# Recurrence readout: halves added on GpSimd, two steps summed at once on VectorE, scaled r and negated v moved to VectorE

## What was changed

GpSimd's product goes into one of two buffers, and a second GpSimd instruction adds the two halves of each row of 8, which leaves 4 numbers for every sum, in a ring of four steps. VectorE sums two steps of them at once, after every even step. VectorE also scales r, a span of steps at a time, and multiplies v by its negated norm factor straight into the ring, four steps at a time; the norm's last product covers k alone in return. `state` of the step waits for GpSimd's product of the step before by a semaphore of its own.

```diff
-STEPS = 6
+STEPS = 5
+HALVES = 4
+R_AT = (None, 8, 44)
...
+        def scale_v(lo, hi):
+            return nrm[:, 8 * lo:8 * hi].rearrange("p (t h) -> p t h", h=8)[:, :, Q4:].unsqueeze(3).broadcast_to(
+                [128, hi - lo, Q4, D])
...
-                pool.wait_ge(normed, 1)
-                minus_v(0)
-                scale_r(0)
-                minus_v(1)
                 for t in range(1, T + 1):
-                    pool.wait_ge(recur, STEPS * t + 2 - (t == T))
-                    if t % 4 == 1:
-                        pool.wait_ge(r_scaled, t // 4 + 1)
+                    pool.wait_ge(recur, STEPS * t + (3 if t < T else 1))
+                    pool.wait_ge(r_scaled, span_of(t - 1) + 1)
+                    if t > 2:
+                        pool.wait_ge(half_ready, t - 2)
                     nc.gpsimd.tensor_tensor(
-                        rprod.rearrange("p (h i j) -> p h i j", h=4, i=D),
+                        rprods[t % 2].rearrange("p (h i j) -> p h i j", h=4, i=D),
                         state[t % 2].rearrange("p (h i j) -> p h i j", h=4, i=D),
                         rkv[:, t - 1, 0:32].rearrange("p (h d) -> p h d", d=D).unsqueeze(2).broadcast_to(
                             [128, 4, D, D]), ALU.mult).then_inc(rprod_ready, 1)
-                    if t % 4 == 0 and 8 <= t + 4 < T:
-                        minus_v(t // 4 + 1)
-                    if t % 4 == 2 and t + 2 < T:
-                        scale_r((t + 2) // 4)
+                    pool.wait_ge(rprod_ready, t)
+                    if t > HALVES:
+                        pool.wait_ge(read_done, (t - HALVES + 1) // 2)
+                    rp = rprods[t % 2].rearrange("p (n j) -> p n j", j=D)
+                    nc.gpsimd.tensor_tensor(half[:, (t - 1) % HALVES, :, :], rp[:, :, 0:D // 2], rp[:, :, D // 2:D],
+                                            ALU.add).then_inc(half_ready, 1)
...
-                link(V.tensor_tensor(nv2, nv2, root_eta[:].unsqueeze(1).broadcast_to([128, 2 * n, Q4]), ALU.mult))
+                    eta4 = root_eta[:].unsqueeze(1).broadcast_to([128, n, Q4])
+                    link(V.tensor_tensor(nv8[:, :, 0:Q4], nv8[:, :, 0:Q4], eta4, ALU.mult))
+                    link(V.scalar_tensor_tensor(nv8[:, :, Q4:], nv8[:, :, Q4:], -1.0, eta4, ALU.mult, ALU.mult))
...
-                kv = rkv[:, lo:hi, 32:96].rearrange("p t (h d) -> p t h d", d=D)
-                V.tensor_tensor(kv, kv, nv8.unsqueeze(3).broadcast_to([128, n, 8, D]), ALU.mult).then_inc(normed, 1)
+                m = 8 if general else Q4
+                kv = rkv[:, lo:hi, 32:32 + D * m].rearrange("p t (h d) -> p t h d", d=D)
+                V.tensor_tensor(kv, kv, nv8[:, :, 0:m].unsqueeze(3).broadcast_to([128, n, m, D]), ALU.mult).then_inc(normed, 1)
...
                 def read_out(t):
-                    dve.wait_ge(rprod_ready, t)
-                    V.tensor_reduce(wkv[:, t, :].rearrange("p (h d) -> p h d", d=D),
-                                    rprod.rearrange("p (h i j) -> p h i j", h=4, i=D), AX.X, ALU.add
-                                    ).then_inc(recur, 1)
+                    dve.wait_ge(half_ready, t)
+                    r = (t - 2) % HALVES
+                    V.tensor_reduce(wkv[:, t - 1:t + 1, :], half[:, r:r + 2, :, :], AX.X, ALU.add).then_inc(read_done, 1)
+
+                def scale_r(k):
+                    lo, hi = ROWS[k]
+                    dve.wait_ge(turned, FIRST[k] + 3 * (SPANS[k][1] - SPANS[k][0]))
+                    r4 = rkv[:, lo:hi, 0:32].rearrange("p t (h d) -> p t h d", d=D)
+                    V.tensor_tensor(r4, r4, pw[:, lo + 1:hi + 1, :].unsqueeze(3).broadcast_to([128, hi - lo, Q4, D]),
+                                    ALU.mult).then_inc(r_scaled, 1)
+
+                def minus_v(m):
+                    dve.wait_ge(normed, span_of(min(4 * m + 4, T - 1)) + 1)
+                    V.tensor_tensor(prods[:, 4 * (m % 2):4 * (m % 2) + 4, :, D].rearrange("p t (h d) -> p t h d", d=D),
+                                    rkv[:, 4 * m + 1:4 * m + 5, 64:96].rearrange("p t (h d) -> p t h d", d=D),
+                                    scale_v(4 * m + 1, 4 * m + 5), ALU.mult).then_inc(minus_v_set, 1)
...
                     dve.wait_ge(recur, base + 2)
+                    if t > 1:
+                        dve.wait_ge(rprod_ready, t - 1)
                     V.tensor_tensor(state[1 - u][:, :], state[u][:, :], upd, ALU.subtract).then_inc(recur, 1)
+                    if t % 4 == 0 and t + 4 < T:
+                        minus_v(t // 4 + 1)
                     dve.wait_ge(minus_v_set, t // 4 + 1)
                     dve.wait_ge(recur, base + 3)
                     V.tensor_reduce(err, p[:, :, :, :], AX.X, ALU.add).then_inc(recur, 1)
-                    if t:
+                    if t and t % 2 == 0:
                         read_out(t)
```

More of the change, by code:

```diff
@@ L75, with span_of @@
 ORDER = (*range(KEEP, B), *range(KEEP))
+def span_of(t):
+    return next(k for k, (_, hi) in enumerate(ROWS) if t < hi)
 def plan():
@@ L254, in build @@
         pwi = view(carve((T + 1) * Q4), (T + 1) * Q4).rearrange("p (t h) -> p t h", h=Q4)
-        nrm = view(carve(T * 8), T * 8)
+        nrm = view(carve((T + 1) * 8), (T + 1) * 8)
+        free = S + KT * H * VW
+        half = x1_all[:, free:free + HALVES * 128].rearrange("p (r n j) -> p r n j", r=HALVES, j=D // 2)
+        rprods = [rprod, x1_all[:, free + HALVES * 128:free + HALVES * 128 + 256]]
         fk = view(carve((T - CW * SPANS[-1][0]) * Q4), (T - CW * SPANS[-1][0]) * Q4)
@@ L316, in build @@
         rprod_ready = sem("rprod_ready")
+        half_ready = sem("half_ready")
+        read_done = sem("read_done")
         r_scaled = sem("r_scaled")
@@ L1025, in _ @@
             with pool.If(may_clip):
-                pool.sem_inc(rprod_ready, T)
+                pool.sem_inc(half_ready, T)
             with pool.Else():
[L1028 to L1040, removed]
-                pool.wait_ge(normed, 1)
-                minus_v(0)
-                scale_r(0)
-                minus_v(1)
                 for t in range(1, T + 1):
-                    pool.wait_ge(recur, STEPS * t + 2 - (t == T))
-                    if t % 4 == 1:
-                        pool.wait_ge(r_scaled, t // 4 + 1)
+                    pool.wait_ge(recur, STEPS * t + (3 if t < T else 1))
+                    pool.wait_ge(r_scaled, span_of(t - 1) + 1)
+                    if t > 2:
+                        pool.wait_ge(half_ready, t - 2)
                     nc.gpsimd.tensor_tensor(
-                        rprod.rearrange("p (h i j) -> p h i j", h=4, i=D),
+                        rprods[t % 2].rearrange("p (h i j) -> p h i j", h=4, i=D),
                         state[t % 2].rearrange("p (h i j) -> p h i j", h=4, i=D),
@@ L1087, in _ @@
             link(V.memset(rkv[:, T:T + 1, :], 0.0))
+            link(V.memset(nrm[:, 8 * T:8 * T + 8], 0.0))
             link(V.memset(dk[:, T, :], 0.0))
@@ L1108, in sum_squares, with norm @@
                                 AX.X, ALU.add).then_inc(norm2_ready, 1)
-            def norm(link, k):
+            def norm(link, k, general):
                 lo, hi = ROWS[k]
@@ L1119, in norm @@
                 dve.wait_ge(sig_done, 3)
-                link(V.tensor_tensor(nv2, nv2, root_eta[:].unsqueeze(1).broadcast_to([128, 2 * n, Q4]), ALU.mult))
+                if general:
+                    link(V.tensor_tensor(nv2, nv2, root_eta[:].unsqueeze(1).broadcast_to([128, 2 * n, Q4]), ALU.mult))
+                else:
+                    eta4 = root_eta[:].unsqueeze(1).broadcast_to([128, n, Q4])
+                    link(V.tensor_tensor(nv8[:, :, 0:Q4], nv8[:, :, 0:Q4], eta4, ALU.mult))
+                    link(V.scalar_tensor_tensor(nv8[:, :, Q4:], nv8[:, :, Q4:], -1.0, eta4, ALU.mult, ALU.mult))
                 f = fk[:, 0:Q4 * n].rearrange("p (t h) -> p t h", h=Q4)
@@ L1168, in _ @@
             assert NSP == 3
+            n_more = 1
             def vec_of(tile, t, o):
@@ L1195, in _ @@
                     sum_squares(k)
-                    norm(link, k)
+                    norm(link, k, True)
                 assert n[0] == NSP * n_span
-                dve.sem_inc(chain, NSP)
+                dve.sem_inc(chain, NSP * (1 + n_more))
                 dve.wait_ge(normed, NSP)
@@ L1238, in step @@
                 def step(t):
-                    u, p, base = t % 2, prod[t % RING], STEPS * t + 2 - (t > 0)
-                    dve.wait_ge(recur, base - 1 - (t > 1))
+                    u, p, base = t % 2, prod[t % RING], STEPS * t + 2
+                    dve.wait_ge(recur, base - 1)
                     V.tensor_tensor(p[:, :, :, 0:D], st4[u], over_i(at(dk, t + 1, 0)), ALU.mult).then_inc(recur, 1)
-                    dve.wait_ge(recur, base - (t > 1))
+                    dve.wait_ge(recur, base)
                     V.tensor_tensor(up4, over_j(err), over_i(at(rkv, t, 32)), ALU.mult).then_inc(recur, 1)
@@ L1264, in _ @@
                 turns(3, 5)
```

(20 more changed lines are left out.)

## The computation

```python
r = sigmoid(x_r @ W_r.T + b_r)            # (B, T, 16, 8)
k = l2norm(x_k @ W_k.T + b_k); v = l2norm(x_v @ W_v.T + b_v)
def step(state, rkv):
    r_t, k_t, v_t = rkv
    pred = einsum('bhij,bhj->bhi', state, k_t)
    err = pred - v_t
    state = dec * state - et * (err[..., :, None] * k_t[..., None, :])
    ...
    wkv = einsum('bhij,bhj->bhi', state, r_t)      # the readout
    return (state, wkv)
```

## Where the time went without the edit

| what | value |
|---|---|
| median of 3 runs (lowest, highest) | 1174.17 us (1173.99, 1176.84) |
| the profiled execution's own time | 1174.53 us |
| its span in the profile | 1172.7 us |
| PE, ACT, DVE, POOL busy, share of the span | 94%, 76%, 50%, 9% |
| chain that ended last: PE, DVE | 73%, 22% |
| DVE busy in each 25 us from 150 to 250 us | 25.00, 25.00, 24.88, 25.00 |
| PE busy from 225 to 250, from 250 to 275 us | 20.15, 5.24 |

### Its profile

One profiled execution on the slowest core, in us unless ns is written; L12 is line 12 of the kernel. 1 busy time (PEld: TensorE's weight loads), 2 busy tenths in 40 slices (PEclk: granted clock), 3 DMA queues, 4 the chain that ended last, 5 costly groups with the idle time before them and its releaser, 6 DMA issues.

```text
span 1172.7 us, 30415 instructions
## 1 busy us (share of the span) xinstructions
PE 1100.8 (94%) x11415; PEld 559.1 (48%) x11415; DVE 581.3 (50%) x1839; ACT 892.3 (76%) x1369; POOL 110.2 (9%) x165
## 2 busy tenths in 40 slices
PE   7879999936999999999999999999999995999997
PEld 3457666623334444444444434444444442677775
DVE  7999999997231131321312213122131122788886
ACT  4567656746888998989989989898998993655654
POOL 2243455522000000000000000000000000000000
PEclk9899999978899999999999999999999997999999
DMA  4488999950221221312212113122131200000000
GB/s 158 167 282 323 412 410 410 348 216 1 68 100 57 81 86 55 111 55 81 86 55 99 67 64 102 55 84 82 55 111 55 81 30 2 1 15 7 7 15 15
DMA packets 32317, 132.22 MB, mean 113 GB/s; under 512 B 4384, under 2 KB 11532, under 8 KB 32140
## 3 DMA queue, kind: packets, MB, share of 16 engines
q1 hardware_dynamic: 32268, 131.62, 31.3%
HBM read 78.00 MB, written 53.61 MB: 112 GB/s over the span
## 4 chain that ended last, share of the span: by engine, by line
PE 73%; DVE 22%; issue 3%; ACT 1%; DMA 0%; POOL 0%; DVEq 0%; SPq 0%; ACTq 0%; POOLq 0%
PE ps L611 30%; PE ps L625 26%; PE ps L764 5%; DVE ps L1250 4%; PE ps L752 4%; PE ps L757 4%; DVE ps L1243 3%; DVE arena L1241 3%; DVE arena L1231 3%; PE ps L607 1%; DVE arena L1244 1%; DVE arena L1101 1%; PE ps L745 1%; DVE arena L1129 1%; DVE arena L1247 1%
## 5 line engine op out<-in xcount | busy, mean ns | idle before, releaser
L953 ACT ACTIVATE arena<-ps 128x400 f32<-128x400 f32 (+4 forms) x864 | 610.1, 762 | 66.5 <-PE ps L611 37.4
L611 PE MATMUL ps<-arena 32*128 32x400 f32 (+1 forms) x3072 | 383.6, 544 | 0.9 <-issue 0.7
L625 PE MATMUL ps<-arena 128*18 128x200 f32 x6144 | 337.0, 336 | 3.2 <-issue 2.9
L625 PEld LDWEIGHTS ps<-arena 128*18 128x18 f32 x6144 | 142.3, 97 | 265.3 <-issue 118.6
L1381 DVE COPY arena<-ps 128x400 f32<-128x400 f32 x32 | 18.4, 574 | 379.3 <-PE ps L625 379.3
L611 PEld LDWEIGHTS ps<-arena 32*128 32x128 f32 (+1 forms) x3072 | 126.7, 177 | 131.7 <-ACT arena L953 103.9
L525 PEld LDWEIGHTS ps<-wv_s,arena 128*128 128x128 f32 (+1 forms) x768 | 89.6, 189 | 23.0 <-DMA arena<-ctxT_dram 10.5
L525 PE MATMUL ps<-wv_s,arena 128*128 128x128 f32 (+1 forms) x768 | 98.0, 281 | 2.0 <-DMA arena<-ctxT_dram 1.5
L530 PE MATMUL ps<-arena,wk_s 128*128 128x482 f32 (+1 forms) x192 | 85.1, 578 | 0.0
L1050 POOL TENSOR_TENSOR arena<-arena 128x256 f32<-128x256 f32 x100 | 72.7, 727 | 129.4 <-DVE arena L1241 128.6
L1583 DVE SCALAR_TENSOR_TENSOR arena<-ps,arena 100x128 f32<-100x128 f32 x256 | 71.7, 343 | 22.9 <-PE ps L764 20.8
(11 more groups left out here) (165 smaller groups left out, 910.2 us busy)
## 6 DMA issues: line engine op xcount, KB each, us to landing
arena<-v_d SPq DMA_DIRECT2D x30, 864.0 KB, 4.4
arena<-ctxT_dram SPq DMA_DIRECT2D x32, 722.0 KB, 8.3
arena<-k_d SPq DMA_DIRECT2D x30, 722.0 KB, 4.1
v_d<-arena SPq DMA_DIRECT2D x22, 864.0 KB, 9.9
k_d<-arena SPq DMA_DIRECT2D x22, 722.0 KB, 10.9
v_d<-x_all SPq DMA_DIRECT2D x10, 864.0 KB, 10.9
k_d<-x_all SPq DMA_DIRECT2D x10, 722.0 KB, 11.9
arena<-xT_b_dram SPq DMA_DIRECT2D x1, 1600.0 KB, 9.4
```

What stands on the lines that cost most here:

```text
L611: return nc.tensor.matmul(ps[0:m, bank, 0:4 * T], kT[u][lo:lo + 32, t * 128:t * 128 + m], qbd[u][lo:lo + 32, :, :], start=True, stop=True)
L625: last = nc.tensor.matmul(ps[32 * j:32 * j + 2 * VW, ACC, un * 200:un * 200 + 200], vst[u][0:m, t, c:c + 2 * VW], pexp[t % 3][0:m, o:o + 200],
L953: nc.scalar.activation(pexp[t % 3][0:m, 4 * T * lo:4 * T * hi].rearrange("p (a n) -> p a n", a=hi - lo), ps[0:m, bank:bank + hi - lo, 0:4 ...
```

## On the chip

The kernel needs nearly the same time, 0.25% more.

| | before | after |
|---|---|---|
| median of 15 runs each, us | 1174.67 | 1177.60 |
| lowest, highest | 1173.82, 1178.35 | 1176.33, 1180.24 |
| span of the profiled execution | 1172.7 | 1174.5 |
| first L1241 / L1264 to the last readout (the loop) | 218.84 | 221.75 |
| DVE busy, POOL busy, share of the span | 50%, 9% | 49%, 11% |

The ratio to the kernel before is 1.0025, 95% interval 1.0018 to 1.0033: slower by a quarter of a per cent, where 4 us less was forecast. The loop (100 steps) grew by 2.9 us, as much as the medians did. In the one pair of profiled executions the span grew by only 1.8 us: the loop starts 0.5 us later, and what follows it was 1.6 us shorter there; the profiled execution after the change is the fastest of its 15 (1176.33 us).

The account below looks back on a forecast made before the run. VectorE, without a gap from 50 to 250 us, was taken to bound the kernel, with cross attention waiting for it. Savings of 16 us less 4.6, 5.5, 1 and 0.5 left 4.4, rounded to 4: 1170.2 us, range 1164.5 to 1177.0.

Parts of the forecast that it names:

- one readout in two steps spares 16 us: VectorE's readout in the recurrence: read once in two steps, it would spare 50 x 0.32 = 16 us.
- the negated v costs 4.6 us on VectorE: Negating v moves to VectorE: 128 elements, about 0.19 us, 24 times, 4.6 us in all.
- scaling r and the norm's shorter product cancel: On VectorE, scaling r adds as many elements as the norm's last product drops (3328 to 1664): no net cost.
- The 0.5 us put down for that instruction: One more chained instruction in each norm was to add about 0.5 us in all.
- the longer chain behind the last step: After the last step of the recurrence, the longer GpSimd chain was to add another 0.5 us.
- the readout would wait: VectorE waits 0.21 us for GpSimd after every second even step, costing another 5.5 us or so.
- the halves stand at 1.74 us of the step: GpSimd's added halves are ready at 1.74 us of the step; VectorE reaches the readout at 1.53 us.
- The two hand-overs: Passing work between engines in the chain before the readout: two waits, estimated at 0.05 us each.
- the 4.4 us forecast as a gain: Whole kernel: 16 - 4.6 - 5.5 - 1 - 0.5 = 4.4 us saved, rounded to 4 us.
- The way to the slower side that was named: GpSimd's strided addition takes 0.65 us; VectorE waits 0.24 us more at 50 readouts, 12 us: 1182 us; slower: chance 0.14.

## Looking back

### Why the prediction was wrong

The change made the kernel slower, 1174.67 to 1177.60 us, because the readout, now one instruction in two steps, stands at the end of a GpSimd chain of 1.89 us within the same step, while VectorE's own work up to there is 1.53 us. The chain is VectorE's first instruction of the step (line 1241 before the change, L1264 after it, which multiplies the state by the key factor), GpSimd's product, its addition, and three hand-overs from one to the next. What was saved on readouts, 15.8 us, went to waits for that chain (8.7 us more), to the negated v (5.2 us) and to an L1264 held back by GpSimd's addition (4.5 us). The waits are the main cause: with the readout moved one step later, and nothing else changed, the kernel took 1166.81 us against 1175.44 us for the kernel before on that chip (ratio 0.9932, 0.9915 to 0.9949). The loop of 100 steps lost 11.5 of its 221.75 us, some 10 of them waits.

Point by point:

- That one readout in two steps spares 16 us was right: the readouts went from 32.3 to 16.5 us.
- That the negated v costs 4.6 us on VectorE was about right: 5.2 us. In half of the even steps it runs in time that would be waited away anyhow, as the prediction said.
- That scaling r and the norm's shorter product cancel was right: 1.88 and 1.89 us for the same 1664 numbers, and 0.6 us more in all with the norms' added instruction. The 0.5 us put down for that instruction, and as much for the longer chain behind the last step, were given without a row; they came out near, at 0.6 us and 0.54 us (the wait for the last readout, 0.84 to 1.38 us).
- That the readout would wait was right in its mechanism. The step that failed is its sum, "the halves stand at 1.74 us of the step, while VectorE reaches the readout at 1.53 us". They stand at 1.89 us. Of the 0.15 us that were missing, 0.10 us are the stretched L1264 at the head of the chain, and 0.05 us the addition, 0.46 us in place of the 0.41 us of another GpSimd product of 128 numbers. The two hand-overs were put at 0.05 us each, for which no row was given; they measured 0.08 and 0.03 us, the same in all. Over the loop the stretched L1264 (42 of 50 even steps) cost 4.5 us, forecast at nothing; the waits cost 8.7 us against 6.0 (5.5, and 0.5 behind the last step), and the negated v 0.6 us more than forecast. That makes 7.8 us, about the distance of 7.3 us from the 4.4 us forecast as a gain to the 2.9 us of loss.
- The stretched L1264 was missing from the prediction as a mechanism. L1264 reads state and key factor from SBUF, and when it starts while GpSimd's addition of the odd step still runs, it is held. With the addition replaced by a memset of the same 0.46 us, which reads nothing, L1264 fell from 0.52 to 0.41 us and the loop by 5.2 us (median 1174.34 against 1177.60 us). With GpSimd's product started earlier, beside L1264, L1264 took 0.77 us and the kernel 1184.15 us. In the kernel before, L1241 never met a GpSimd instruction, because the product waited for it and GpSimd was done with each step's work before the next; this is why no row of its trace showed the hold.
- The way to the slower side that was named, an addition of 0.65 us, did not come: it took 0.46 us. The slower time came from the start of the chain, where L1264 was stretched, and only 0.05 us of a step from the addition.

The rule of the Trainium skill, page "SBUF — State Buffer", section "Who interferes with whom", is that a VectorE instruction with two SBUF inputs contends with a GpSimd instruction that reads SBUF and not with one that only writes. The traces here agree: L1264 took 0.52 and 0.77 us beside reading instructions, 0.41 us beside the memset. The prediction did not use the rule.

### What to carry to other kernels

When work moves from an engine that sets the pace to a helper, write down when the helper's last result is due and when it comes; if the consumer need not have it in this step, read it one step later. Before adding to the helper, look which instructions of the pacing engine its work will newly run beside: their durations in the trace before hold only for the neighbours that they had there. And check what stands just behind the shortened stage: here TensorE was done with the keys and values of the cross attention only some 7 us ahead of the recurrence. The later readout shortened the loop by 8.6 us against the kernel before, and then the recurrence ended 0.3 us behind TensorE, so little more can be won without touching the keys and values.

### What the runs showed of the hardware

L1264 (the product of state and key factor) is let go at about the same place in three kinds of overlap. If the held L1264 took its usual 0.42 us once it was let go, it began 0.13 or 0.14 us before the profile's end of the GpSimd instruction each time: 216.89 - 0.42 = 216.47 against 216.60 us beside the addition, 217.51 - 0.42 = 217.09 against 217.22 us beside the product that was started earlier, and 219.40 - 0.42 = 218.98 against 219.12 us where it came late beside that product. The negated v, which also reads two tensors from SBUF, started 0.09 us before the end of a product (217.60 against 217.69) and kept the 0.38 us that it has alone. The hold works in both directions, since an addition that came 0.04 us after L1264 took 0.69 us in place of 0.46. The same page of the Trainium skill, "SBUF — State Buffer", says in its section "SBUF: two separate sides" that the one which starts first gets the shared port pair for its whole instruction and the other "fully blocks". Both orders were seen here, with the hand-over 0.13 us ahead of the end that the profile shows. VectorE instructions that read at most one tensor from SBUF (the error times the key, the new state, and the error's sum: L1266, L1272 and L1277) kept their 0.42, 0.42 and 0.49 us beside the product and the addition.
